# Half 1's modifier MLP ahead of half 0's, with the mixed tiles' adapters beside the MLP and four plain tiles at the end

### What is the reference?

```python
def adapter(role, x):               # layers 0, 2 and 3
    h = gelu(x @ W_down[role] + b_down[role])
    y = x + h @ W_up[role] + b_up[role]
    return (y - mean(y)) * rsqrt(var(y) + 1e-5) * gamma[role] + beta[role]

def layer1(x, target_codes):
    attn_out = softmax((x @ Wq) @ (x @ Wk).T * scale) @ (x @ Wv) @ Wp + bp
    cms_out = gelu(attn_out @ cW1 + cb1) @ cW2 + cb2 + one_hot(target_codes)
    modifier = gelu(concat(attn_out, cms_out) @ mW1 + mb1) @ mW2 + mb2
    return clip(x + cms_out + modifier, 0, 1)

out = adapter3(role, adapter2(role, layer1(adapter0(role, x))))
```

### Which lines change?

The modifier phases are swapped: half 1 first, then half 0, whose sum comes out in two quarters. Layers 2 and 3 go through the tiles in the order 4, 5, 6, 7, 0, 1, 2, 3, so that the mixed tiles stand among the modifier steps of half 0, and tiles 2 and 3 are the last. The attention part of the first three hidden tiles of the first modifier phase is issued as steps of its own ahead of the content part (`hidden_ahead`). Besides: down and up weights signal on semaphores of their own; the read of a role number leaves its bounds check out; the statistics carry a third group whose content is epsilon, so that the addition of epsilon is gone, and the power writes beside mean and variance; ScalarE runs a one-column Exp ahead of each scores step; and later weights are fetched two passes at a time. The rest replaces the tile number by its place in the new order.

```diff
 PASSES = FULL + 2 * len(MESSY)
-ORDER = {0: (0, 1, 2, 3, 6, 7, 4, 5), 2: tuple(range(WIN)), 3: tuple(range(WIN))}
+LATE = (4, 5, 6, 7, 0, 1, 2, 3)
+ORDER = {0: (0, 1, 2, 3, 6, 7, 4, 5), 2: LATE, 3: LATE}
 HALF_FULL = 4
 EARLY = (0, 1, 2, 3, 6, 7)
-LAST = (WIN - 2, WIN - 1)
+LAST = LATE[-2:]
+FULL_FIRST = 6
 SLOTTED = PASSES - len(LAST)
...
 
-PHASES = ((0, HALF), (HALF, HALF), (0, HALF), (HALF, HALF))
-FINALS = ((0, HALF), (HALF, HALF // 2), (HALF + HALF // 2, HALF // 2))
+PHASES = ((0, HALF), (HALF, HALF), (HALF, HALF), (0, HALF))
+FINALS = ((HALF, HALF), (0, HALF // 2), (HALF // 2, HALF // 2))
 STAGE = 3
...
         ("weights", 6), ("hidden", 1, 2), ("hidden", 1, 3), ("hidden", 1, 4), ("weights", 7), ("hidden", 1, 5),
-        ("hidden", 1, 6), ("hidden", 1, 7), ("outer", 1, 0), ("weights", 8), ("hidden", 2, 0), ("hidden", 2, 1),
-        ("hidden", 2, 2), ("hidden", 2, 3), ("weights", 9), ("hidden", 2, 4), ("hidden", 2, 5), ("hidden", 2, 6),
-        ("hidden", 2, 7), ("outer", 2, 0), ("load", 2, 0), ("load", 2, 1), ("hidden", 3, 0), ("down", 2, 0),
-        ("hidden", 3, 1), ("load", 2, 2), ("up", 2, 0), ("down", 2, 1), ("hidden", 3, 2), ("load", 2, 3),
-        ("center", 2, 0), ("hidden", 3, 3), ("up", 2, 1), ("turn", 2, 0), ("center", 2, 1), ("hidden", 3, 4),
-        ("down", 3, 0), ("down", 2, 2), ("turn", 2, 1), ("hidden", 3, 5), ("down", 2, 3), ("down", 3, 1),
-        ("outer", 3, 0), ("hidden", 3, 6), ("up", 2, 2), ("center", 2, 2), ("up", 2, 3), ("hidden", 3, 7),
-        ("outer", 3, 1), ("up", 3, 0), ("close", 3, 0), ("turn", 2, 2), ("outer", 3, 2), ("up", 3, 1),
-        ("outer", 3, 3), ("down", 3, 2), ("center", 2, 3), ("outer", 3, 4), ("load", 2, 4), ("close", 3, 1),
-        ("down", 2, 4), ("finish", 3, 0), ("load", 2, 5), ("up", 3, 2), ("outer", 3, 5), ("up", 2, 4),
-        ("finish", 3, 1), ("turn", 2, 3), ("center", 2, 4), ("close", 3, 2), ("finish", 3, 2), ("outer", 3, 6),
-        ("down", 2, 5), ("outer", 3, 7), ("down", 3, 3), ("load", 2, 6), ("load", 2, 7), ("turn", 2, 4),
-        ("up", 2, 5), ("up", 3, 3), ("center", 2, 5), ("down", 2, 6), ("down", 2, 7), ("close", 3, 3), ("up", 2, 6),
-        ("turn", 2, 5), ("up", 2, 7), ("finish", 3, 3), ("down", 3, 4), ("center", 2, 6), ("center", 2, 7),
-        ("down", 3, 5), ("up", 3, 4), ("close", 3, 4), ("finish", 3, 4), ("turn", 2, 6), ("turn", 2, 7),
-        ("up", 3, 5), ("down", 3, 6), ("close", 3, 5), ("up", 3, 6), ("close", 3, 6), ("down", 3, 7),
-        ("finish", 3, 5), ("finish", 3, 6), ("up", 3, 7), ("close", 3, 7), ("finish", 3, 7),
+        ("hidden", 1, 6), ("hidden", 1, 7), ("outer", 1, 0), ("weights", 8), ("hidden_ahead", 2, 0),
+        ("hidden_ahead", 2, 1), ("hidden_ahead", 2, 2), ("hidden", 2, 0), ("hidden", 2, 1), ("hidden", 2, 2),
+        ("hidden", 2, 3), ("weights", 9), ("hidden", 2, 4), ("hidden", 2, 5), ("hidden", 2, 6), ("hidden", 2, 7),
+        ("outer", 2, 0), ("load", 2, 4), ("hidden", 3, 0), ("hidden", 3, 1), ("hidden", 3, 2), ("down", 2, 4),
+        ("load", 2, 5), ("hidden", 3, 3), ("up", 2, 4), ("down", 2, 5), ("center", 2, 4), ("hidden", 3, 4),
+        ("up", 2, 5), ("turn", 2, 4), ("load", 2, 6), ("load", 2, 7), ("hidden", 3, 5), ("center", 2, 5),
+        ("down", 3, 4), ("hidden", 3, 6), ("down", 2, 6), ("turn", 2, 5), ("hidden", 3, 7), ("outer", 3, 0),
+        ("outer", 3, 1), ("outer", 3, 2), ("up", 2, 6), ("outer", 3, 3), ("down", 2, 7), ("center", 2, 6),
+        ("up", 3, 4), ("up", 2, 7), ("turn", 2, 6), ("down", 3, 5), ("close", 3, 4), ("outer", 3, 4), ("load", 2, 0),
+        ("up", 3, 5), ("center", 2, 7), ("down", 2, 0), ("close", 3, 5), ("finish", 3, 4), ("down", 3, 6),
+        ("load", 2, 1), ("finish", 3, 5), ("outer", 3, 5), ("up", 2, 0), ("turn", 2, 7), ("center", 2, 0),
+        ("outer", 3, 6), ("outer", 3, 7), ("load", 2, 2), ("up", 3, 6), ("down", 2, 1), ("down", 3, 7),
+        ("turn", 2, 0), ("load", 2, 3), ("close", 3, 6), ("finish", 3, 6), ("up", 2, 1), ("up", 3, 7),
+        ("down", 2, 2), ("center", 2, 1), ("down", 2, 3), ("close", 3, 7), ("up", 2, 2), ("turn", 2, 1),
+        ("up", 2, 3), ("center", 2, 2), ("down", 3, 0), ("center", 2, 3), ("finish", 3, 7), ("down", 3, 1),
+        ("turn", 2, 2), ("up", 3, 0), ("close", 3, 0), ("turn", 2, 3), ("up", 3, 1), ("finish", 3, 0),
+        ("down", 3, 2), ("close", 3, 1), ("down", 3, 3), ("up", 3, 2), ("close", 3, 2), ("up", 3, 3),
+        ("finish", 3, 1), ("finish", 3, 2), ("close", 3, 3), ("finish", 3, 3),
     ]
...
         yB = [place(f"yB{i}", [P, D], F32) for i in range(YSLOTS)]
-        statsA = place("statsA", [P, YSLOTS, 6], F32)
-        mvA = place("mvA", [P, YSLOTS, 2], F32)
-        rstdA = place("rstdA", [P, YSLOTS, 2], F32)
-        statsB = place("statsB", [P, YSLOTS, 6], F32)
-        mvB = place("mvB", [P, YSLOTS, 2], F32)
-        rstdB = place("rstdB", [P, YSLOTS, 2], F32)
+        statsA = place("statsA", [P, YSLOTS, 9], F32)
+        mvA = place("mvA", [P, YSLOTS, 3], F32)
+        statsB = place("statsB", [P, YSLOTS, 9], F32)
+        mvB = place("mvB", [P, YSLOTS, 3], F32)
         table = {}
...
 
+        def turn_of(c):
+
+            return LATE.index(c)
+
         def lane_a(layer, c):
...
                 if (layer, n) in last_at:
-                    found.append((wd_last[layer, n], wu_last[layer, n], w_last_in[layer, n], 32))
+                    found.append((wd_last[layer, n], wu_last[layer, n], wd_last_in[layer, n], wu_last_in[layer, n], 16))
                     continue
                 kind, i = home(layer, n)
-                down, up, done = (wdA, wuA, wA_in) if kind == "A" else (wdB, wuB, wB_in)
-                found.append((down[i % WSLOTS], up[i % WSLOTS], done[i % WSLOTS], 32 * (i // WSLOTS + 1)))
+                down, up, down_in, up_in = (wdA, wuA, wdA_in, wuA_in) if kind == "A" else (wdB, wuB, wdB_in, wuB_in)
+                s = i % WSLOTS
+                found.append((down[s], up[s], down_in[s], up_in[s], 16 * (i // WSLOTS + 1)))
             return found
...
                 _, values = nc.values_load_multi_w_load_instructions(
-                    chunk_role_i[0:1, columns.start:columns.stop], engines=[mybir.EngineType.SP], min_val=0, max_val=R - 1)
+                    chunk_role_i[0:1, columns.start:columns.stop], engines=[mybir.EngineType.SP], min_val=0, max_val=R - 1,
+                    skip_runtime_bounds_check_because="VectorE makes these numbers of two comparisons or clamps them")
                 role.update(zip(columns, values))
 
-            def fetch(layer, r, down, up, done):
+            def fetch(layer, r, down, up, down_in, up_in):
                 sp.dma_start(down[:, :, :],
                              a[down_w[layer]].rearrange("r (k p) n -> r p k n", p=P)[bass.ds(r, 1), :, :, :]
-                             .rearrange("r p k n -> (r p) k n")).then_inc(done, 16)
+                             .rearrange("r p k n -> (r p) k n")).then_inc(down_in, 16)
                 sp.dma_start(up[:, :],
-                             a[up_w[layer]][bass.ds(r, 1), :, :].rearrange("r p n -> (r p) n")).then_inc(done, 16)
+                             a[up_w[layer]][bass.ds(r, 1), :, :].rearrange("r p n -> (r p) n")).then_inc(up_in, 16)
 
             def adapter_weights(layer, n):
                 c, column = passes_of(layer)[n]
                 kind, i = home(layer, n)
-                slot, down, up, done = (i % WSLOTS, *((wdA, wuA, wA_in) if kind == "A" else (wdB, wuB, wB_in)))
+                slot = i % WSLOTS
+                down, up, down_in, up_in = (wdA, wuA, wdA_in, wuA_in) if kind == "A" else (wdB, wuB, wdB_in, wuB_in)
                 if i >= WSLOTS:
                     user, m = USERS[kind][i - WSLOTS]
                     if user == 3:
                         sp.wait_ge(upB_ps, place_of(3, passes_of(3)[m][0]) + 1)
                     else:
                         sp.wait_ge(upA_ps, lane_a(user, passes_of(user)[m][0]) + 1)
-                fetch(layer, role[column], down[slot], up[slot], done[slot])
+                fetch(layer, role[column], down[slot], up[slot], down_in[slot], up_in[slot])
 
...
             for layer, n in last_at:
-                fetch(layer, role[passes_of(layer)[n][1]], wd_last[layer, n], wu_last[layer, n], w_last_in[layer, n])
-            for n in range(WSLOTS, SLOTTED):
-                adapter_weights(2, n)
-                adapter_weights(3, n)
+                fetch(layer, role[passes_of(layer)[n][1]], wd_last[layer, n], wu_last[layer, n],
+                      wd_last_in[layer, n], wu_last_in[layer, n])
+            for n in range(WSLOTS, SLOTTED, 2):
+                for layer in (2, 3):
+                    adapter_weights(layer, n)
+                    adapter_weights(layer, n + 1)
             sp.wait_ge(rows_in_ready, 1)
             row = {(c, j): load_row(sp, c, j) for c in LAST for j in range(0, 2)}
             for c in LAST:
-                sp.wait_ge(out_ready, c + 1)
```

(135 more changed lines are left out.)

### Where does the old version spend its time?

How to read it: one execution, slowest core, us unless ns; L and a number is a source line. 1 busy time by engine, 2 the same in 40 slices (tenths; PEclk the granted TensorE clock), 3 DMA queues, 4 the chain that set the end, 5 groups by cost and what they waited for, 6 DMA issues and landing times.

```text
span 198.4 us, 3113 instructions
## 1 busy us (share of the span) xinstructions
PE 185.7 (94%) x1031; PEld 158.2 (80%) x1031; DVE 117.1 (59%) x307; ACT 80.5 (41%) x162; POOL 43.9 (22%) x70
## 2 busy tenths in 40 slices
PE   7998889979999999999999999999999999999960
PEld 7876777878988688778888888888888989998840
DVE  2896988899359905984183532041352157479982
ACT  0652656344697404682055444003546242222420
POOL 8375648200000005000050000000110013064552
PEclk9999999999999999999999999999999999999996
DMA  4669488992600230140000061000100005242002
GB/s 108 221 146 329 120 276 277 233 307 77 203 3 12 95 106 0 61 154 0 0 0 0 3 180 31 0 0 3 55 0 0 3 0 153 87 132 83 19 34 79
DMA packets 18585, 17.82 MB, mean 90 GB/s; under 512 B 2049, under 2 KB 16970, under 8 KB 18570
## 3 DMA queue, kind: packets, MB, share of 16 engines
q1 hardware_dynamic: 16720, 14.60, 24.2%
q0 software_dynamic: 1024, 2.37, 4.5%
q10 hardware_dynamic: 826, 0.67, 1.0%
HBM read 16.58 MB, written 1.05 MB: 89 GB/s over the span
## 4 chain that ended last, share of the span: by engine, by line
PE 64%; DVE 17%; ACT 6%; DMA 5%; issue 4%; SPq 2%; POOL 2%; DVEq 0%; ACTq 0%; POOLq 0%
PE bank L630 17%; PE bank L632 16%; PE bank L631 16%; PE bank L742 4%; PE bank L757 4%; DMA wuA<-in_L_cond_W_up 2%; DMA role_col_i<-in_itok_B 2%; PE bank L797 2%; DVE g_l L1392 2%; ACT g_h L1020 2%; ACT g_full L1017 1%; PE bank L735 1%; DVE mw_l L1240 1%; DVE yA L1312 1%; PE bank L767 1%
## 5 line engine op out<-in xcount | busy, mean ns | idle before, releaser
L1392 DVE TENSOR_TENSOR g_l<-g_full,g_h 128x512 fp32r<-128x512 f32 x32 | 21.7, 690 | 36.7 <-ACT g_h L1020 36.5
L1017 ACT ACTIVATE g_full<-bank,vecs 128x512 f32<-128x512 f32 x32 | 22.2, 693 | 43.8 <-PE bank L632 39.9
L1501 POOL TENSOR_TENSOR rstdA<-rstdA,power 128x1 f32<-128x1 f32 x16 | 9.9, 616 | 72.4 <-DVE rstdA L1248 72.4
L1020 ACT ACTIVATE g_h<-bank,vecs 128x512 fp32r<-128x512 f32 x32 | 22.0, 689 | 0.0
L1528 POOL TENSOR_TENSOR x1T<-x1T,cms_full 128x512 f32<-128x512 f32 x4 | 6.0, 1502 | 57.8 <-DVE cms_full L1407 57.8
L630 PE MATMUL bank<-g_h,mw_h 128*128 128x256 f32 (+1 forms) x48 | 16.0, 334 | 0.0
L632 PE MATMUL bank<-g_h,mw_l 128*128 128x256 f32 (+1 forms) x48 | 15.2, 318 | 0.0
L631 PE MATMUL bank<-g_l,mw_h 128*128 128x256 f32 (+1 forms) x48 | 15.2, 318 | 0.0
L630 PE MATMUL bank<-ao_h,mw_h 128*128 128x512 f32 x32 | 13.0, 407 | 0.0
L630 PE MATMUL bank<-g_h,cw_h 128*128 128x512 f32 x32 | 12.5, 392 | 0.5 <-DVE ao_l L1385 0.5
L630 PE MATMUL bank<-ao_h,cw_h 128*128 128x512 f32 x32 | 12.8, 399 | 0.2
(11 more groups left out here) (262 smaller groups left out, 446.8 us busy)
## 6 DMA issues: line engine op xcount, KB each, us to landing
stage<-in_L_cond_mW SPq DMA_DIRECT2D x6, 512.0 KB, 3.4
stage<-in_L_cond_cW SPq DMA_DIRECT2D x4, 512.0 KB, 5.6
wdA<-in_L_cond_W_down SPq DMA_DIRECT2D x14, 128.0 KB, 2.5
wuA<-in_L_cond_W_up SPq DMA_DIRECT2D x14, 128.0 KB, 3.4
wdB<-in_L_cond_W_down SPq DMA_DIRECT2D x12, 128.0 KB, 2.7
wuB<-in_L_cond_W_up SPq DMA_DIRECT2D x12, 128.0 KB, 3.0
wd_last<-in_L_cond_W_down SPq DMA_DIRECT2D x4, 128.0 KB, 2.2
wu_last<-in_L_cond_W_up SPq DMA_DIRECT2D x4, 128.0 KB, 2.3
```

What stands on the lines that cost most here:

```text
L1017: act.activation(g_full[n % 2][:, 0:width], bank[b][:, 0:width], ACT.Gelu, bias=bias)
L1020: act.activation(g[0][:, j, 0:width], bank[b][:, 0:width], ACT.Gelu, bias=bias).then_inc(g_high, 1)
L1392: dve.tensor_tensor(g[1][:, j, 0:width], g_full[n % 2][:, 0:width], g[0][:, j, 0:width].bitcast(F32), ALU.subtract).then_inc(g_ready, 1)
L1501: pool.tensor_tensor(var[:, k, 1:2], var[:, k, 0:1], power[:, :], ALU.pow).then_inc(done, 1)
```

### How long did it take before?

| | us |
|---|---|
| time, median of 3 runs (range) | 200.12 (199.79 to 200.36) |
| profiled execution, own time | 200.01 |
| its span | 198.4 |
| TensorE busy | 185.7 (94%) |
| VectorE busy | 117.1 (59%) |
| ScalarE busy | 80.5 (41%) |
| GpSimd busy | 43.9 (22%) |
| time from issue to landing, down weights / up weights of lane A | 2.5 / 3.4 |
| VectorE, one add or subtraction of 128x512 | 0.69 |
| TensorE, distance between successive 512-column matmuls of the modifier MLP | 0.23 |

### Did it help?

Run time went up by 0.66%.

The changed kernel takes 201.29 us (median of 41 runs, 200.58 to 205.21); the kernel before takes 199.99 us (41 runs, 199.43 to 201.49). The ratio is 1.0066, with a 95% interval of 1.0052 to 1.0079: slower by about 1.3 us, where 197.6 us was forecast. The traced execution of the changed kernel took 200.52 us with a span of 198.7 us, so it is one of its quicker ones. Ratios and intervals leave out slow executions, here the one of 205.21 us; medians and ranges hold all.

What follows compares the result with a forecast made beforehand. TensorE was taken to bound the kernel until the last modifier sum, then VectorE's closing queue. 200.1 - 2.5 (queue) + 0.7 (TensorE passes) - 0.7 (start) = 197.6 us, range 195.4 to 200.1.

Steps and rivals of the forecast that it cites:

- The closing stretch as a queue on VectorE: After the last modifier sum, VectorE's queue of the last tiles' work was to shrink by about 2.5 us.
- the eight operations that mixed tiles cost: VectorE's masks and scale-and-shift operations for two mixed tiles, about 0.42 us each, 3.4 us, mostly behind the last sum.
- the steps that added epsilon: Some nine 0.15 us steps in VectorE's closing queue; removing them, with their links, was to save 1.5 to 2 us.
- The mixed passes inside the MLP: On TensorE in the full stage, mixed tiles' doubled down and up passes were to cost about 0.7 us more.
- The attention products ahead: At the modifier's start, 18 matmuls, 4.1 us, were to cover add, copy and subtraction of some 0.7 us each.
- The front: At the start, shorter role reads, separate down-weight signal and shorter statistics were to give perhaps 0.7 us before TensorE limits.
- The rival: Mixed chains stall TensorE several tenths each in the full stage; a scatter's slot wait stretches the end: 201.3 us; slower 0.13.

### Why was the prediction wrong?

The forecast was 197.6 us, a gain of 2.5 us from a shorter queue on VectorE after the last modifier sum, less 0.7 us for TensorE, and 0.7 us at the front. Measured were 201.3 us against 200.0 us. The main cause is the scatter of the sixth tile: in the new order it starts so late that GpSimd ends after everything else, and with it left out the changed kernel took 2.1 us less.

**What made the kernel slower.** The changed kernel ends when GpSimd ends, about 6 us after VectorE's finish of the sixth tile: 0.80 us to the start of the scatter, 2.78 us to its last landing, 0.23 us, a closing drain of 1.94 us and 0.23 us to the end of the span. Before the change the sixth finish stood 3.05 us ahead of the eighth and last (192.41 and 195.46 us), so that this tail and that of the last direct stores ended together, at 197.98 and 198.01 us. In the new list of steps tile 1 is the sixth, and its finish stands behind tile 3's statistics: it is over at 192.76 us, 1.47 us ahead of the last finish at 194.23 us, though all it needed was ready at 190.5 us. The last finish came 1.2 us earlier, the sixth 0.3 us later, and the sixth decides. With this one scatter left out, its 128 rows unwritten, the changed kernel took 199.38 instead of 201.51 us, 2.1 us less; the kernel before took 0.4 us less by the same omission, within its noise. Part of the effect is on the direct stores: they had landed 2.81 to 2.87 us after the last finish in the three traces of the new order with the scatter, and 2.32 to 2.38 us after it in the other five. A kernel with only the sixth tile's finish moved forward in the list was not run, so what that would give back is not shown. The Trainium skill, "Perfetto Trace Analysis", section "DMA Instruction — SWDGE (GPSIMD)", says that such an instruction's end in the profile is the end of making descriptors and not of moving data. The trace agrees: the instruction ends at 194.60 and the last landing is signalled at 196.34 us. The Trainium skill, "DMA: Bandwidth & Descriptors", section "Anatomy of one DMA — SWDGE (gpsimd) path", gives 2.0 us and the bytes over 436e3 per us, an estimate of 2.3 us for 128 KB. For the last scatter 2.46 to 2.81 us were measured over five traces, and the measurement decides.

**The closing stretch as a queue on VectorE: the step that failed.** The prediction took a busy VectorE for the limit and its work for time. The work did shrink: after the last modifier matmul VectorE was busy 12.97 us instead of 14.91 us, 1.9 of the 2.5 us forecast. (Of the eight operations that mixed tiles cost, six lay there, 2.5 us of 3.4 us; of the steps that added epsilon there were eight, not nine, 1.2 us.) But its idle time in that stretch grew from 2.13 to 3.40 us, and the last finish came only 0.66 us nearer to the last modifier matmul (16.37 for 17.03 us). The engines were a chain and not one queue. An example from the changed kernel, VectorE and then GpSimd:

```profile
181.14 0.20 DVE L1279 BATCH_NORM_AGGREGATE mvA<-statsA 128x2 f32<-128x9 f32 x1
...
181.68 0.20 DVE L1279 BATCH_NORM_AGGREGATE mvB<-statsB 128x2 f32<-128x9 f32 x1
183.26 0.54 DVE L1342 TENSOR_SCALAR yA<-bank,mvA 128x256 f32<-128x256 f32 x1 [1.38 <-POOL mvA L1537]
```

```profile
181.57 1.04 POOL L1552 DMA_INDIRECT out<-yB,from_row_i  x1 [1.58 <-DVE yB L1370]
182.64 0.58 POOL L1537 TENSOR_TENSOR mvA<-mvA,power 128x1 f32<-128x1 f32 x1
```

The aggregation of `mvA` was done at 181.34 us; its power waited for a scatter of 1.04 us on GpSimd, and VectorE stood 1.38 us. And the 0.66 us was more than lost at the end: from the last finish to the end of the span the kernel took 4.51 us instead of 2.98 us. The prediction counted one store after the last finish and no path through GpSimd; it put this term at nothing.

**The mixed passes inside the MLP: right in kind, too small.** A mixed tile makes two down and two up passes, and 0.7 us more on TensorE was forecast for them. From the start of the MLPs to the last modifier matmul the changed kernel took 113.51 us, the old order with all other parts kept 112.49 us: 1.0 us. The MLP's own matmuls are 480 in both; those of down and up passes are 71 instead of 62 in the records and take 9.7 us instead of 7.8 us from start to start, while transposes and biases take 0.4 us less and the MLP's matmuls 0.4 us less. In two of the traces TensorE's weight load also waited for tile 0's down weights, in one of them 0.55 us, for a stretch of 114.15 us in all. SyncE issued them at 169.3 to 169.6 us, behind loads that wait for layer 3's first up pass. Fetching them earlier took the wait away and brought the stretch back to 113.51 us, but only 0.1 to 0.3 us of the median, which the intervals do not separate from nothing.

**The attention products ahead: right.** Three tiles of attention products, 4.1 us, were to cover the add, copy and subtraction of the content sum that had only just ended. The first modifier phase took 21.76 us to its outer product (97.87 to 119.63 us), before 21.75 us (99.50 to 121.25 us). They were covered without a gap.

**The front: right in sign, half the size.** 0.7 us was forecast ahead of the MLPs. With the role reads, separate weight signals, shorter statistics and early Exp alone, the MLPs began 1.53 us earlier (64.46 for 65.99 us) and the kernel took 198.47 us against 200.10 us. The first weights were issued at 9.16 instead of 10.74 us. Which of the four brings how much was not tried apart.

**The rival.** The prediction's way to a slower kernel gave 201.3 us from stalls of TensorE inside the full stage and a slot wait for a scatter. The time came, but by luck and another way: a stall of about half a microsecond was seen in single traces, and no slot wait; the scatter cost its time as the last to end.

**The sum.** A second trace of the changed kernel, whose execution took 201.50 us and so stands at the median, has against the kernel before 1.3 us less at the front, 1.7 us more in the MLPs, 0.7 us less to the last finish and 1.6 us more from there to the end: 1.3 us more, the measured loss. The first trace, of 200.52 us, has 0.3 us more in all (1.6 less, 1.1 more, 0.7 less, 1.5 more). The medians say how much is the new order's. The small parts alone took 198.47 us and the changed kernel 201.51 us, 3.0 us more. Of these 2.1 us go with the last scatter; 0.3 us more go when the later weights of layer 2 are also fetched first, which the intervals do not separate from nothing; and 0.6 us are left, near the 1.0 us that the MLP stretch is longer less the 0.3 us by which the last finish is nearer. The small parts gain 1.6 us, so the whole is 1.3 to 1.4 us slower.

### What carries over to other kernels?

Before shortening the work of the engine that looks full at the end, follow every engine to its own end, its last transfer's landing and its closing drain included: two paths that tie hide each other, and a new order of the last tiles can bring one forward and leave the other as the limit. A tile that leaves by a scatter on GpSimd has to be finished well ahead of the tiles that leave by direct stores; here 3 us ahead was a tie and 1.5 us was too little. When small independent edits come with a reordering, time them apart: here they gained 1.6 us and the reordering cost 3.0 us.

### What did the runs show of the hardware?

- GpSimd's closing drain took 1.94 us in all five traces in which it followed the wait for a last scatter. With the last scatter left out it took 1.86 to 2.16 us in three traces, but ran beside the last stores. The views of busy time do not show it.
- A scatter of 128 rows of 1 KB occupied GpSimd for 0.97 to 1.06 us. The last one of a kernel was signalled as landed 2.46 to 2.81 us after its start; over all scatters of the output in eight traces it was 2.43 to 3.44 us.
- The direct stores of the last tile, on two queues, had landed 2.32 to 2.38 us after the last finish where no scatter started close ahead of it, and 2.81 to 2.87 us after it where one had started 0.67 us ahead; leaving that scatter out gave the shorter time.
- `bn_aggr` over nine numbers instead of six took 196 ns instead of 182 ns, and the step of 154 ns that added epsilon was gone.
